# Early-fusion transformer block with a mixture of experts: expert weights in a fixed two-step rhythm, and what stood ahead of the first spread moved behind it

## The chip, the cores and the metric

One core of a Trainium2 chip runs the whole program. The metric is device time in microseconds (us) of one execution, taken as the median of the runs. The engines have short names here: PE (TensorE), DVE (VectorE), ACT (ScalarE), POOL (GpSimd) and SP (SyncE, which issues most of the DMAs).

## The reference, cut to what matters

```python
h = concat([cls, patches(x) @ W + b, txt])           # 16 images, 1 + 49 + 128 = 178 tokens of 192 channels
h = h + attention(layernorm(h))                      # 12 heads of 16 channels, softmax over 178 keys
y = layernorm(h)
g, idx = top_k(logits(y), 2)                         # router over 8 experts, two per token; energy and fatigue are a bias of it
W1 = w_fast1 + m_gate1 * w_slow1 + h_fast1           # 192 x 768, per expert
W2 = w_fast2 + m_gate2 * w_slow2 + h_fast2           # 768 x 192, per expert
out = h + sum over the two experts: gate * (square(relu(y @ W1 + b1)) @ W2 + b2)
```

All of it is float32.

## The kernel before

**Stages.** A prologue loads the images, cuts them into patches (seven columns w, each transposed on PE and multiplied with `tok_W`) and prepares the attention weights. Then `run_steps` runs a software pipeline over s = -2 ... 17. In step s the batch (image) f = s is projected to q, k and v; the scores of g = s - 1 are taken and their maxima found by DVE; the exponentials and values of bk = s - 2 are made by ACT and PE; r1 = s - 3 leaves attention and r0 = s - 4 goes through the router. After step 17 come 52 tiles of 128 token slots through the experts' two layers (lines 815 to 895 on PE), each added to the output by an indirect DMA of POOL (line 1798).

**Order.** Every engine runs its own list of instructions in the order of the code. A step has twelve sub-steps u on PE, ACT and DVE. In a step, SP loads the rows of `hA` and `hR`, waits for `qk_hi` and `qk_lo` and spreads them over `qpack` and `kdiag` (`spread_heads`, nine DMAs, lines 469 and 473), waits for the transposed maxima `mT` and sends them into two rows of `qpack` (line 526), and then loads expert weights (`load_weights`). The next step's first scores on PE (line 687) wait for the spread, its first transposed scores (line 701) for the maxima.

**Expert weights.** An expert's matrices are built in three transfers: `w_fast` into its place in `experts` (SP, `FAST_AT`), `h_fast` added there by an accumulating DMA of POOL (`hebb_up`, line 1669, and `hebb_down`, line 1677), and `w_slow` into the one staging tile `stage_s` (SP). DVE then adds `stage_s` times the gate (`combine_up`, `combine_down`, line 1244) at sub-step u = 8. "Up" is the first layer, a DMA of 128 rows by 768 and one of 128 by 384 (the tail, whose source has an outer dimension of two halves); "down" is the second. Dictionaries keyed by the step say when each is issued or used:

```python
HEBB_UP_AT = {1: 1, 2: 2, 3: 3, 6: 4, 9: 5, 12: 6, 15: 7}
SLOW_UP_AT = {0: 1, 2: 2, 4: 3, 7: 4, 10: 5, 12: 6, 14: 7}
UP_AT = {0: 0, 2: 1, 4: 2, 6: 3, 9: 4, 12: 5, 14: 6, 16: 7}
```

**POOL.** In a step POOL waits until the maxima have landed before it issues `hebb_up` or `hebb_down`; behind those stand, in an even step from 6 on, `slot_tokens` (line 1728), and then the reciprocal roots of both layer norms (`rsqrt`, lines 1655 to 1660), for which ACT's `normalize2` (line 963, u = 1 of the next step) waits. From step 7 on, each odd step begins on POOL with eight indirect DMAs that scatter token rows into the slots (`scatter`, line 1683).

**Warm products.** `keep_warm` on PE multiplies the identity with itself into a bank that nobody reads; 22 such products stand at the start of step 2. In the profile one product is two entries.

**Routing.** DVE picks the two experts in 17 small operations (`route`): numbers 0 to 7 at the end of an odd step, 8 to 16 in the even step after it, between the maxima.

Of the kernel before, what the change touches and what calls it, by code (L numbers as in the profile page):

```python
# [86 lines left out]
def build_program(nc, x, txt, tok_w, tok_b, cls, w_qkv, b_qkv, w_out, b_out, router_w, probe_w, router_emb,  # L87
# [3 lines left out]
    with ctx:  # L91
# [296 lines left out]
        def _(sp):  # L388
# [22 lines left out]
            sp.dma_start(mg[:, 0, :], m_gate1.rearrange("(a n) -> a n", a=1).to_broadcast([128, E])).then_inc(s_sm, 16)  # L411
            sp.dma_start(mg[:, 1, :], m_gate2.rearrange("(a n) -> a n", a=1).to_broadcast([128, E])).then_inc(s_sm, 16)
            sp.dma_start(empty[:], empty_slots).then_inc(s_sm, 16)
            sp.dma_start(hd3[:, 0, :], cls[0].to_broadcast([B, C])).then_inc(s_hd, 16)
# [484 lines left out]
        def _(act):  # L899
# [7 lines left out]
            act.wait_ge(s_x[0], 16)  # L907
            sc.dma_start(tokb, tok_b.rearrange("(a n) -> a n", a=1).to_broadcast([NTOK, C])).then_inc(s_tb, 16)
            for qk in range(2):
                for pp in range(2):  # L910
# [945 lines left out]
```

## Time and profile before

| | us |
|---|---|
| median of 3 runs | 720.09 |
| the three runs | 719.87, 720.09, 1050.24 |
| the profiled execution | 716.81 |
| its span, first to last instruction | 715.0 |

The profiled execution has 1.8 us around its span, and is 3.3 us under the median. PE is busy for 85% of the span, DVE for 58%, ACT for 42%, POOL for 40%. The 1050.24 us run is far from the other two and is left aside. In the trace, step 1 begins at 78.0 us, step 7 at 208.4, step 17 at 424.5, and the stage of the tiles at about 446; a step is taken to begin with PE's first score product of it.

### The profile page before, as it was taken

What the parts mean: (1) busy time and instruction counts of PE and PEld (TensorE: products, weight loads), DVE (VectorE), ACT (ScalarE), POOL (GpSimd) and SP (SyncE); (2) the same over time, 40 slices, a digit from 0 to 9 for tenths busy, and PEclk for the clock granted to TensorE, in tenths of its full rate; (3) what the DMA queues carried; (4) which work ended last, traced back from release to release, by engine and by line L of the source; (5) the groups of instructions that cost most, each with busy time, mean ns of one, the idle gap of its engine ahead of it and who ended that gap; (6) DMA issues with size and microseconds to landing.
All of it is one profiled execution on the core that took longest, in us unless ns stands there. A gap on an engine that the chain in (4) does not pass through costs nothing.

```text
span 715.0 us, 15146 instructions
## 1 busy us (share of the span) xinstructions
PE 607.9 (85%) x4492; PEld 504.5 (71%) x4493; DVE 415.5 (58%) x1200; ACT 303.7 (42%) x964; POOL 283.1 (40%) x390
## 2 busy tenths in 40 slices
PE   5843569979998979969897899997899999999991
PEld 5742466757666756747676557997889999999991
DVE  6330625456784858838665675765766555555551
ACT  1221114344562645536444353644445555554450
POOL 6030121034145364634736336367463333333332
PEclk8875565577995998979968786998999999999996
DMA  9483776874653673744666342133243232223321
GB/s 220 97 200 113 188 187 128 188 127 100 174 108 90 136 204 72 154 140 102 154 129 163 87 81 73 30 59 56 40 86 71 41 46 41 43 43 44 44 23 17
DMA packets 75769, 73.26 MB, mean 102 GB/s; under 512 B 17002, under 2 KB 64678, under 8 KB 75670
## 3 DMA queue, kind: packets, MB, share of 16 engines
q1 hardware_dynamic: 48664, 51.99, 27.6%
q0 software_dynamic: 25536, 19.66, 18.8%
q10 hardware_dynamic: 1508, 0.87, 0.6%
q8 instruction: 30, 0.49, 0.3%
q14 instruction: 31, 0.25, 0.1%
HBM read 44.72 MB, written 15.95 MB: 85 GB/s over the span
## 4 chain that ended last, share of the span: by engine, by line
PE 49%; DMA 20%; issue 8%; SPq 6%; DVE 6%; ACT 4%; another core or an unknown queue 3%; POOL 2%; POOLq 0%; DVEq 0%; ACTq 0%
DMA out_rows<-probs,gate_row 9%; PE pQ L841 8%; PE pQ L719 6%; PE pS L830 4%; PE pS L687 4%; PE pV L650 3%; PE pS L825 3%; PE pT L701 3%; PE pT L825 3%; DMA qpack<-mT 3%; DMA experts<-in_L_tok_W 3%; PE pT L599 2%; DMA experts<-in_L_ffn_h_fast 2%; DMA hA<-h_tokens 2%
## 5 line engine op out<-in xcount | busy, mean ns | idle before, releaser
L1014 ACT ACTIVATE probs<-pT 89x356 f32<-89x356 f32 x192 | 88.4, 463 | 171.6 <-PE pT L701 133.6
L1798 POOL DMA_INDIRECT out_rows<-probs,gate_row x52 | 87.2, 1676 | 138.2 <-DMA out_rows<-probs,gate_row 72.5
L1464 DVE TENSOR_REDUCE mx<-pS 89x2 f32<-89x356 f32 x192 | 95.8, 519 | 71.2 <-PE pS L687 44.2
L841 PE MATMUL pQ<-experts,vboth 128*128 x624 | 111.7, 328 | 1.3 <-DVE vboth L1562 1.3
L687 PE MATMUL pS<-kdiag,qpack 96*89 96x356 f32 x192 | 77.9, 410 | 41.0 <-DMA kdiag<-qk_lo 20.1
L841 PEld LDWEIGHTS pQ<-experts,vboth 128*128 128x128 f32 x624 | 101.1, 191 | 2.8 <-issue 2.2
L1558 DVE TENSOR_TENSOR vboth<-stage_s 128x384 f32<-128x384 f32 x104 | 57.9, 560 | 48.5 <-ACT stage_s L1081 43.9
L701 PE MATMUL pT<-qpack,kdiag 98*89 98x178 f32 x384 | 75.7, 292 | 7.1 <-DMA qpack<-mT 2.8
L701 PEld LDWEIGHTS pT<-qpack,kdiag 98*89 98x89 f32 x384 | 65.6, 189 | 14.4 <-issue 5.3
L719 PE MATMUL pQ<-probs,vboth 89*32 89x178 f32 x512 | 67.6, 391 | 9.5 <-ACT probs L1014 8.8
L1683 POOL DMA_INDIRECT slots<-slot_rows,rowi x64 | 64.9, 1013 | 23.7 <-issue 21.2
L687 PEld LDWEIGHTS pS<-kdiag,qpack 96*89 96x89 f32 x192 | 35.8, 189 | 52.8 <-DVE mx L1464 20.9
L825 PE MATMUL pS<-vboth,up_w 128*128 128x128 f32 x312 | 62.6, 283 | 6.9 <-issue 6.7
L999 ACT COPY vboth<-pX 128x128 f32<-128x128 f32 x52 | 13.8, 265 | 118.7 <-PE pX L671 111.5
L825 PE MATMUL pT<-vboth,up_w 128*128 128x128 f32 x312 | 61.1, 278 | 0.0
L1669 POOL DMA_DIRECT2D experts<-in_L_ffn_h_fast x16 | 19.5, 1362 | 95.5 <-DMA qpack<-mT 71.5
L1453 DVE COPY up_w<-experts 128x1158 f32 x52 | 40.4, 778 | 29.1 <-issue 28.3
L825 PEld LDWEIGHTS pS<-vboth,up_w 128*128 128x128 f32 x312 | 49.5, 194 | 10.1 <-issue 8.4
L719 PEld LDWEIGHTS pQ<-probs,vboth 89*32 89x32 f32 x512 | 27.1, 127 | 33.2 <-issue 12.9
L830 PE MATMUL pS<-sxt,up_w 64*128 64x128 f32 x312 | 49.2, 292 | 0.0
L830 PE MATMUL pT<-sxt,up_w 64*128 64x128 f32 x312 | 49.2, 292 | 0.0
L825 PEld LDWEIGHTS pT<-vboth,up_w 128*128 128x128 f32 x312 | 48.1, 195 | 0.0
(272 smaller groups left out, 1283.3 us busy)
## 6 DMA issues: line engine op xcount, KB each, us to landing
xs<-slots SPq DMA_DIRECT2D x52, 97.0 KB
experts<-in_L_ffn_w_fast SPq DMA_DIRECT2D x8, 576.0 KB
experts<-in_L_ffn_h_fast POOLq DMA_DIRECT2D x8, 576.0 KB, 13.8
stage_s<-in_L_ffn_w_slow SPq DMA_DIRECT2D x8, 576.0 KB, 5.5
qpack<-qk_hi SPq DMA_DIRECT2D x32, 133.5 KB
kdiag<-qk_hi SPq DMA_DIRECT2D x64, 66.8 KB
experts<-in_L_ffn_w_fast SPq DMA_DIRECT2D x8, 384.0 KB
experts<-in_L_ffn_h_fast POOLq DMA_DIRECT2D x8, 384.0 KB, 5.8
```

The lines of the kernel that those rows point to most:

```text
L687: mm(pS[u % 2][0:HT, 0:2 * T], qpack[g % NBUF][0:96, p, a * HT:(a + 1) * HT], kdiag[g % NBUF][0:96, :, p, :], start=True, stop=True).then_ ...
L701: last = mm(pT[u % 2][0:HT, hh * T:(hh + 1) * T], kdiag[bk % NBUF][0:98, hh, p, a * HT:(a + 1) * HT], qpack[bk % NBUF][0:98, p, :], start= ...
L719: last = mm(dst, vaug[bk % NBUF][:, a, h, :], probs[:, u % UR, hh, :], start=(a == 0), stop=(a == 1))
L825: mm(U[x_][par][:, p * 128:(p + 1) * 128], up_w[par][:, c0:c0 + 128], sxa[par], start=(p == 0), stop=False, skip_group_check=True)
L830: last = mm(U[x_][par][:, p * 128:(p + 1) * 128], up_w[par][rows, c0:c0 + 128], sxt[par][rows, :], start=False, stop=(p == 2), skip_group_ ...
L841: last = mm(pQ[:, 0:C], hid[par][:, k * 128:(k + 1) * 128], experts[:, bass.ds(ew, 1), c0:c0 + C].rearrange("p a w -> p (a w)"), start=(k ...
L1014: sc.activation(probs[:, u % UR].rearrange("p h t -> p (h t)"), pT[u % 2][0:HT, 0:2 * T], ACT.Exp).then_inc(ex_ok[u % UR], 1)
L1453: v.tensor_copy(up_w[par][:].unsqueeze(1), experts[:, bass.ds(e, 1), 0:UPC]).then_inc(w1_ok, 1)
L1464: v.tensor_reduce(mx[:, :, pp, a], pS[u % 2][0:HT, 0:2 * T].rearrange("p (h t) -> p h t", h=2), AX.X, ALU.max).then_inc(mx_ok[u % UR], 1)
L1558: v.tensor_tensor(hid[par][:, i * HH:(i + 1) * HH], r_, r_, ALU.mult).then_inc(hid_ok, 1)
L1683: g.indirect_dma_start(slots_dram, bass.IndirectOffsetOnAxis(ap=rowi[:, c, a:a + 1], axis=0), slot_rows[:, a, c, :], None).then_inc(sc_don ...
L1798: g.indirect_dma_start(out, bass.IndirectOffsetOnAxis(ap=gate_row[r][:, 1:2].bitcast(U32), axis=0), ygate[r % 2], None, compute_op=ALU.add ...
```

## The change

Expert e now takes two steps: `w_fast` in step 2e - 1, `hebb_up` and both parts of `w_slow` in step 2e, `hebb_down` and the first layer's combining in 2e + 1, the second layer's in 2e + 2. Expert 0 is combined in steps 1 and 2 and not in step 0. In the prologue, the loads of the attention weights and of the token bias move from ACT to POOL; the five small broadcasts (energy, fatigue, two gates, the empty row) move from SP's prologue behind the first spread, the fills of spare rows wait for them in step 1, and the 768 KB broadcast of `b2` moves from ahead of the first spread into step 3. In step 0 the rows of batch 2 are loaded behind the spread. 24 warm products are put behind the weights' transposes, 16 at the end of step 0. Routing operations 5 to 7 move from the odd step's end into the even step, and a maximum is taken ahead of a reciprocal.

```diff
-        FAST_AT = {0: 1, 1: 2, 2: 3, 5: 4, 8: 5, 11: 6, 14: 7}
-        HEBB_UP_AT = {1: 1, 2: 2, 3: 3, 6: 4, 9: 5, 12: 6, 15: 7}
-        HEBB_DOWN_AT = {1: 1, 3: 2, 4: 3, 7: 4, 10: 5, 13: 6, 16: 7}
...
+        FAST_AT = {2 * e - 1: e for e in range(1, E)}
+        HEBB_UP_AT = {2 * e: e for e in range(1, E)}
+        HEBB_DOWN_AT = {2 * e + 1: e for e in range(1, E)}
+        SLOW_UP_AT = {2 * e: e for e in range(1, E)}
+        SLOW_DOWN_AT = {2 * e: e for e in range(1, E)}
+        UP_AT = {2 * e + 1: e for e in range(E)}
...
+        DOWN_AT = {2 * e + 2: e for e in range(E)}
...
+        WARM_LN, WARM_SPREAD = 24, 16
...
-            sp.dma_start(b2_bc[:], b2.rearrange("(a e) n -> a (e n)", a=1).to_broadcast([128, E * C]).rearrange(
-                "p (e n) -> p e n", e=E)).then_inc(s_b2, 16)
-            sp.wait_ge(s_sm, 16 * small_loads)
-            sp.dma_start(h_dram[N:N + 8, :], empty[0:8, 0:C]).then_inc(s_hd, 16)
+            def load_small():
+
+                sp.dma_start(fe_in[:, 0:E], energy.rearrange("(a n) -> a n", a=1).to_broadcast([HT, E])).then_inc(s_sm, 16)
...
             def fill_rows():
 
+                sp.wait_ge(s_sm, 16 * small_loads)
+                sp.dma_start(h_dram[N:N + 8, :], empty[0:8, 0:C]).then_inc(s_hd, 16)
...
-                if on(a2) and a2 >= 2:
+                if on(a2) and a2 > 2:
                     load_hA(a2)
...
                     spread_heads(f)
+                if a2 == 2:
+                    load_hA(a2)
+                    load_small()
                 if s == 1:
                     fill_rows()
+                if s == 3:
+                    sp.dma_start(b2_bc[:], b2.rearrange("(a e) n -> a (e n)", a=1).to_broadcast([128, E * C]).rearrange(
+                        "p (e n) -> p e n", e=E)).then_inc(s_dummy, 16)
...
+            pe.wait_ge(emb_ok, GRID - 1)
+            keep_warm(WARM_LN, pT[1])
...
+                if s == 0:
+                    keep_warm(WARM_SPREAD, pT[1])
...
-                FIRST_HALF = ((), (), (), (), (), (), (), (), (), (), (0, 1, 2), (3, 4, 5, 6, 7))
-                SECOND_HALF = ((), (8, 9), (10, 11), (12,), (13, 14), (15, 16), (), (), (), (), (), ())
+                FIRST_HALF = ((), (), (), (), (), (), (), (), (), (), (0, 1), (2, 3, 4))
+                SECOND_HALF = ((5, 6), (7, 8), (), (9, 10), (11, 12), (13, 14), (15, 16), (), (), (), (), ())
...
-                    if u == 2 and on(r1):
-                        attended(r1, 1)
...
+                    if u == 2 and on(g):
+                        maximum(5)
+                    if u == 3 and on(r1):
+                        attended(r1, 1)
```

SP's list from the last of the prologue's row stores (`h_tokens<-experts`) to the end of step 0 and the start of step 1, before (`b_bc` is `b2`'s broadcast):

```order
L424 DMA h_tokens<-experts 7x1344 x16
L408 DMA stage_s<-in_L_ffn_w_slow 128x768
L408 DMA stage_s<-in_L_ffn_w_slow 128x1x384
L408 DMA stage_s<-in_L_ffn_w_slow 128x6x192
L428 DMA b_bc<-in_L_ffn_b 128x1536
L431 DMA h_tokens<-empty 8x192
L441 DMA hA<-h_tokens 96x192 x2
L469 DMA qpack<-qk_hi 32x2x534 x2
L473 DMA kdiag<-qk_hi 16x2x534 x4
L469 DMA qpack<-qk_lo 32x2x534
L473 DMA kdiag<-qk_lo 16x2x534 x2
L404 DMA experts<-in_L_ffn_w_fast 128x768
```

And now, to the same place (the weights of expert 1 that followed the spread are no longer there):

```order
L420 DMA h_tokens<-experts 7x1344 x16
L407 DMA stage_s<-in_L_ffn_w_slow 128x768
L407 DMA stage_s<-in_L_ffn_w_slow 128x1x384
L407 DMA stage_s<-in_L_ffn_w_slow 128x6x192
L470 DMA qpack<-qk_hi 32x2x534 x2
L474 DMA kdiag<-qk_hi 16x2x534 x4
L470 DMA qpack<-qk_lo 32x2x534
L474 DMA kdiag<-qk_lo 16x2x534 x2
L442 DMA hA<-h_tokens 96x192 x2
L426 DMA experts<-in_L_ffn_energy 89x8
L427 DMA experts<-in_L_ffn_fatigue 89x8
L428 DMA mg<-in_L_ffn_m_gate 128x8
```

The broadcast, the empty row and the load of `hA` stood ahead of the spread; now nothing but the staged weights does, and the small loads stand behind it.

POOL's list in the prologue, from the zeroing of `kdiag` to the first weights, before:

```order
L1646 MEMSET kdiag 98x2136 x3
L1647 MEMSET powers 89x2
L1648 MEMSET powers 89x2
L1783 DMA kdiag<-const_head_select 2x2136 x3
L1785 ISA
L1785 TENSOR_TENSOR experts<-experts,powers 8x1
L1669 DMA experts<-in_L_ffn_h_fast 128x768
```

And now:

```order
L1651 MEMSET kdiag 98x2136 x3
L1652 MEMSET powers 89x2
L1653 MEMSET powers 89x2
L1656 DMA experts<-in_L_tok_b 112x192
L1660 DMA experts<-in_L_attn_w_qkv 32x3x192 x4
L1661 DMA experts<-in_L_attn_w_qkv 96x2x192
L1795 ISA
L1795 TENSOR_TENSOR experts<-experts,powers 8x1
L1797 DMA kdiag<-const_head_select 2x2136 x3
L1801 DMA bqk<-in_L_attn_b_qkv 32x3x1 x4
L1681 DMA experts<-in_L_ffn_h_fast 128x768
```

Six transfers now stand between the zeroing and the small root (`experts,powers`), for which DVE waits ahead of its first patch.

## Rows read from the trace of the kernel before

**Rows 1.** Busy time by stage: stretch, length, engines' busy time, granted clock, DMA share, GB/s.

```profile
101.80:208.40 106.60, 100.32 (x660) 73.97 (x660) 65.70 (x179) 48.12 (x132) 29.61 (x52) 0.72 0.66 141
208.40:424.50 216.10, 184.71 (x1382) 136.10 (x1380) 143.52 (x444) 102.53 (x283) 105.31 (x191) 0.85 0.53 125
424.50:446.00 21.50, 20.93 (x123) 15.06 (x122) 12.44 (x39) 8.91 (x26) 12.85 (x20) 0.62 0.45 93
446.00:715.00 269.00, 246.62 (x2015) 228.91 (x2013) 155.12 (x440) 125.93 (x478) 114.49 (x97) 0.97 0.29 46
```

**Rows 2.** The same: step 1 in two, steps 3, 5, 14; odd 7 to 15; even 8 to 16.

```profile
88.90:95.70 6.80, 6.80 (x46) 6.67 (x44) 0.00 (x0) 0.51 (x2) 0.00 (x0) 0.73 0.76 194
...
78.00:88.90 10.90, 9.79 (x42) 8.36 (x43) 6.83 (x15) 2.70 (x7) 0.00 (x0) 0.50 0.75 214
...
123.40:147.10 23.70, 23.57 (x129) 17.48 (x127) 12.08 (x30) 8.63 (x23) 3.31 (x7) 0.57 0.71 169
...
173.60:190.40 16.80, 15.86 (x140) 11.98 (x138) 12.93 (x34) 9.77 (x28) 4.42 (x9) 1.00 0.68 149
...
358.30:380.80 22.50, 22.24 (x147) 16.90 (x145) 15.81 (x53) 11.44 (x31) 7.89 (x20) 0.70 0.54 113
...
sum 123.60, PE 98.28 PEld 71.95 DVE 68.44 ACT 48.36 POOL 71.25; mean PE 19.66 PEld 14.39 DVE 13.69 ACT 9.67 POOL 14.25
...
sum 92.50, PE 86.43 PEld 64.15 DVE 75.08 ACT 54.17 POOL 34.06; mean PE 17.29 PEld 12.83 DVE 15.02 ACT 10.83 POOL 6.81
```

**Rows 3.** SP's timeline, end of the prologue to step 1: start, length, instruction, count.

```profile
54.77 5.95 SPq L428 DMA_DIRECT2D b_bc<-in_L_ffn_b  x1
...
69.52 0.79 SPq L441 DMA_DIRECT2D hA<-h_tokens  x2
70.41 1.32 SPq L469 DMA_DIRECT2D qpack<-qk_hi  x2
...
86.95 1.28 SPq L469 DMA_DIRECT2D qpack<-qk_hi  x2
...
92.73 0.58 SPq L435 DMA_DIRECT2D slots<-empty  x1
...
95.33 1.86 SPq L526 DMA_DIRECT2D qpack<-mT  x2
```

**Rows 4.** ACT's and PE's timelines, steps 0 to 2; in brackets idle before, and its releaser.

```profile
56.94 0.41 ACT L1023 ACTIVATE qk_hi<-pR,bqk 128x178 fp32r<-128x178 f32 x1 [0.36 <-PE pR L734]
...
78.03 0.90 PE L687 MATMUL pS<-kdiag,qpack 96*89 96x356 f32 x2 [17.26 <-DMA kdiag<-qk_lo]
...
82.85 0.41 ACT L1023 ACTIVATE qk_hi<-pR,bqk 128x178 fp32r<-128x178 f32 x1 [0.89 <-PE pR L734]
...
101.77 0.60 PE L701 MATMUL pT<-qpack,kdiag 98*89 98x178 f32 x2 [2.76 <-DMA qpack<-mT]
```

**Rows 5.** The chain that ended last, prologue: start, length, what.

```profile
2.83 18.43 DMA experts<-in_L_tok_W
```

**Rows 6.** Last expert's first-layer transfer: its landing, and DVE and PE in step 16.

```profile
DMA to landing us min/median/max: 4.9/9.8/14.6
...
420.68 1.02 DVE L1244 SCALAR_TENSOR_TENSOR experts<-stage_s,mg,experts 128x768 f32<-128x768 f32 x1 [2.76 <-DMA experts<-in_L_ffn_h_fast]
...
422.29 0.34 PE L657 MATMUL pV<-hot,kon 89*89 89x32 f32 x2 [1.06 <-DVE hR L1300]
```

**Rows 7.** Timelines around the start of step 7 on POOL, ACT and PE.

```profile
207.44 2.43 POOL L1669 DMA_DIRECT2D experts<-in_L_ffn_h_fast  x2 [3.52 <-DMA qpack<-mT]
...
211.91 0.99 ACT L963 ACTIVATE xn<-hR,rs 89x192 f32<-89x192 f32 x2 [1.23 <-POOL rs L1660]
...
215.07 0.40 PE L687 MATMUL pS<-kdiag,qpack 96*89 96x356 f32 x1 [1.37 <-DVE mx L1464]
```

**Rows 8.** The scatters' line, and ACT's timeline in step 11.

```profile
L1683 POOL DMA_INDIRECT slots<-slot_rows,rowi x64: 904/922/1757, 214.9 to 534.3; - x64
...
311.75 0.46 ACT L1014 ACTIVATE probs<-pT 89x356 f32<-89x356 f32 x1 [6.16 <-remote]
```

More of the change, by code:

```diff
@@ L236, in build_program @@
         s_x = sems("s_x", 3)
-        s_tb, s_b2, patch_xa, patch_xv = (sem(n) for n in ("s_tb", "s_b2", "patch_xa", "patch_xv"))
+        s_tb, s_bq, patch_xa, patch_xv = (sem(n) for n in ("s_tb", "s_bq", "patch_xa", "patch_xv"))
         patch_tr, patch_ta, patch_tv, patch_mm, emb_ok = (sem(n) for n in (
@@ L367, in build_program @@
         b1_in = small[0:E * HC, 592:720]
-        small_loads = 9
+        small_loads = 5
         PRE_SS = 2
@@ L374, in build_program @@
         PRE_LO = (PRE_WR + 2, PRE_WR + 4)
-        PRE_V = PRE_LO[1] + 3
+        PRE_V = PRE_LO[1] + 1
         PRE_STAGE, PRE_T, PRE_G = 9, 5, 3
@@ L410, in _ @@
             load_fast(0)
[L411 to L414, printed above, removed]
             for w in range(GRID):
@@ L443, in load_hA @@
             def load_hA(b):
-                if b == 2:
-                    sp.wait_ge(s_hd, 16 * (B + 3))
+                if b in (2, B - 1):
+                    sp.wait_ge(s_hd, 16 * (B + 2 if b == 2 else B + 3))
                 sp.wait_ge(xn_ok, n(b, 2))
@@ L906, in _ @@
             sc.dma_start(b1_in, b1.rearrange("e (k p) -> (e k) p", p=128)).then_inc(s_rw, 16)
[L907 to L910, printed above, removed]
-                    src = w_qkv[(2 * qk + pp) * 96:(2 * qk + pp + 1) * 96, :].rearrange("(i x) c -> x i c", i=3)
-                    sc.dma_start(wqk_in[64 * qk + pp:64 * qk + 64:2, :, 0:C], src).then_inc(s_wq, 16)
-            sc.dma_start(wv_in[:, :, 0:C], w_qkv[2 * C:3 * C, :].rearrange("(g p) c -> p g c", p=96)).then_inc(s_wq, 16)
-            for qk in range(2):
-                for pp in range(2):
-                    src = b_qkv[(2 * qk + pp) * 96:(2 * qk + pp + 1) * 96].rearrange("(i x a) -> x i a", i=3, a=1)
-                    sc.dma_start(bqk[64 * qk + pp:64 * qk + 64:2].unsqueeze(2), src,
-                                 allow_slow_non_contiguous=True).then_inc(s_sm, 16)
             def split_patches(w):
@@ L936, in _ @@
                     split_patches(w + 2)
-                if w == 3:
+                if w == 4:
                     act.wait_ge(s_wq, 16 * 5)
@@ L1192, in _ @@
                     assert pre[0] == PRE_NT
-                if w == 3:
+                if w == 2:
                     dve.wait_ge(s_wo, 16 * 4)
@@ L1263, in _, with choice_bias @@
             o_blocks = o_tr.rearrange("p (b x) -> p b x", x=32)
+            def choice_bias():
+                dve.wait_ge(s_sm, 16 * small_loads)
+                pw(v.tensor_scalar(fe_in, fe_in, 0.1, None, ALU.mult))
+                pw(v.tensor_tensor(fe_in[:, 0:E], fe_in[:, 0:E], fe_in[:, E:2 * E], ALU.subtract))
+                pw(v.tensor_copy(bias_e[:], fe_in[:, 0:E].unsqueeze(1).to_broadcast([HT, 4, E])))
             def attended(b, i):
@@ L1535, in step @@
                         lists_soon(u - 9)
+                    if s == 1 and u == 8:
+                        choice_bias()
                     e = UP_AT.get(s)
@@ L1617, in _ @@
                 keep_gate_row(r, r, 0, False)
-            for i in range(8, 17):
+            for i in range(5, 17):
                 route(i, B // 2 - 1)
@@ L1649, in _ @@
             pool.wait_ge(g_pre, 2)
+            pool.wait_ge(s_x[0], 16)
+            pool.dma_start(tokb, tok_b.rearrange("(a n) -> a n", a=1).to_broadcast([NTOK, C])).then_inc(s_tb, 16)
+            for qk in range(2):
+                for pp in range(2):
+                    src = w_qkv[(2 * qk + pp) * 96:(2 * qk + pp + 1) * 96, :].rearrange("(i x) c -> x i c", i=3)
+                    pool.dma_start(wqk_in[64 * qk + pp:64 * qk + 64:2, :, 0:C], src).then_inc(s_wq, 16)
+            pool.dma_start(wv_in[:, :, 0:C], w_qkv[2 * C:3 * C, :].rearrange("(g p) c -> p g c", p=96)).then_inc(s_wq, 16)
             def rsqrt(mv, rs, mv_sem, pe_sem, pow_sem, b):
@@ L1781, in _ @@
             pool.wait_ge(g_pre, 2)
+            pool.wait_ge(v_pre, PRE_SS)
+            g.tensor_tensor(r_sc[:, 1:2], r_sc[:, 0:1], powers[0:E, 2:3], ALU.pow).then_inc(g_pre, 1)
             for i in range(NBUF):
                 pool.dma_start(kdiag[i][96:98], head_select).then_inc(s_zero, 16)
-            pool.wait_ge(v_pre, PRE_SS)
-            g.tensor_tensor(r_sc[:, 1:2], r_sc[:, 0:1], powers[0:E, 2:3], ALU.pow).then_inc(g_pre, 1)
+            for qk in range(2):
+                for pp in range(2):
+                    src = b_qkv[(2 * qk + pp) * 96:(2 * qk + pp + 1) * 96].rearrange("(i x a) -> x i a", i=3, a=1)
+                    pool.dma_start(bqk[64 * qk + pp:64 * qk + 64:2].unsqueeze(2), src,
+                                   allow_slow_non_contiguous=True).then_inc(s_bq, 16)
             hebb_up(0)
```

35 lines of the change are left out of this document (15 added, 20 removed).

## The prediction

> **What bounds the kernel now.** I read the stages first. The tiles take 269.0 us with PE at a granted clock of 0.97 and busy for 246.6, and the change puts nothing there, so they are costed at nothing. Steps 7 to 16 take 216.1 us, with a clock of 0.85, and steps 2 to 6 106.6, with 0.72 [rows 1]. The table by step shows the form of the loss: a step at clock 1.00 lasts 16.8 us (step 5), and one at 0.57 lasts 23.7 (step 3) with the same work on PE [rows 2]. The odd steps from 7 on, in which POOL scatters, last 24.7 on average (123.6 / 5), the even ones 17.5 but for step 14, which lasts 22.5: (92.5 - 22.5) / 4 = 17.5 [rows 2].
>
> Then I read what the start waits for. PE stands idle 17.26 us before the first score product, released at 78.03 by the spread [rows 4]. ACT has the first `qk_hi` ready at 56.94 + 0.41 = 57.35 [rows 4], but SP's queue holds the broadcast of `b2` (issue of 5.95 from 54.77), the empty row and the load of `hA` (issued at 69.52, behind the landing of that row), and only then the spread, at 70.41 [rows 3]. So PE waits for a queue and not for a result. In step 1 it is the same on a smaller scale: `qk_hi` is ready at 82.85 + 0.41 = 83.26 [rows 4], the spread goes out at 86.95, then come the fills (to `slots` at 92.73), and the maxima `mT` leave at 95.33 [rows 3] and release PE at 101.77 after an idle of 2.76 [rows 4].
>
> **The change part by part** (gains against the profiled execution's 716.81).
>
> *First spread, 12.3.* Nothing of the broadcast, the row or the load is ahead of it now. It can go out at 57.35 in place of 70.41: 13.1. From its issue to PE's start it took 78.03 - 70.41 = 7.6, so PE could start at 65.0. PE's own list ran until 78.03 - 17.26 = 60.8, and behind it stand 16 new warm products: 22 of them took 6.80 [rows 2], so 16 take 4.9 and end at 65.7. That is 0.75 past the spread (65.72 against 64.97): 13.06 - 0.75 = 12.3. The 24 others (7.4) stand where PE waits for the last patches and are costed at nothing; were there no wait, they would cost 7.4. Bounds 5 to 13.1.
>
> *Step 1, 3.7.* With `hA` of batch 2 behind the spread and not ahead of the next, SP is free when `qk_hi` is ready. From step 1's start to the transposed scores there were 101.77 - 78.03 = 23.7. Now: 5.2 to `qk_hi` (83.26 - 78.03), 5.8 for the spread's issue (92.73 - 86.95), 2.6 for the fills (95.33 - 92.73), 6.4 for the maxima's journey behind them (to 101.77): 20.0 [rows 3, 4]. The fills now wait for the small loads, with the maxima queued behind them on SP; these loads are issued most of a step earlier, so I cost the added wait at nothing. If they land late, the 3.7 goes. On the other side, the clock was 0.50 in the first half of step 1 [rows 2]; if the warm products hold it, up to half of that 9.79 of PE's work goes too. Bounds 0 to 8.6.
>
> *Prologue, 1.5.* ACT loses six transfers' issue and POOL gets it. Two issues of POOL took 2.43 [rows 7], so six take 7.3. The cost side: POOL's small root, and through it DVE's patch splits, now stand behind six issues (down to -7.3). The gain side: ACT splits patches that much earlier (up to +7.3). The chain of the prologue ran through `tok_W`, 18.43 long [rows 5], which SP issues and whose bytes don't change; so I stay near zero, a fifth of the upper end.
>
> The Trainium skill (DMA: Bandwidth & Descriptors, Issuing engines are not separate DMA queues) says that transfers started by ScalarE, SyncE or GpSimd run on the same 16 engines and interleave, so that another issuer saves only issue time. By that rule this term is 0 and the forecast 686.8; `tok_W`'s 18.43 [rows 5] fits it without proving it.
>
> *Steps 2 to 6, 10.3.* They lasted 106.6: step 2 21.6 (101.8 to 123.4), step 3 23.7, step 4 26.5 (147.1 to 173.6), step 5 16.8, step 6 18.0 (190.4 to 208.4) [rows 1, 2]. In steps 2 and 3, where two experts' weights were in flight (DMA share 0.71 in step 3), the clock stayed low. One expert per two steps halves that traffic. I leave step 2 at 21.6. Step 3 becomes warm, but the `b2` broadcast now stands between its spread and its maxima, as the fills did in step 2, where PE waited 2.76: 16.8 + 2.8 = 19.6 (if its whole issue of 5.95 showed: 22.8). Step 4 I put midway between cold and warm, (23.7 + 16.8) / 2 = 20.3. Steps 5 and 6 stay at 17.4 each. Sum 96.3, gain 10.3. No row shows the new rhythm, so the bounds are wide: -10 (DVE waits for `hebb_up` in steps 3 and 5, 2.76 each as in [rows 6], and `b2` shows in full) to +17 (all five warm).
>
> *Steps 7 to 16, 3.0.* The odd steps are set by the scatters (eight of 0.92 each on POOL) and by waits like ACT's 6.16 in step 11 [rows 8]. The change leaves those where they were: 123.6 stays. Among the even steps, 14 would fall from 22.5 to 17.5, since expert 7's `w_fast` and `w_slow` no longer meet in it: 5.0. Against it, `hebb_up` now stands in steps 8, 10 and 14 too, ahead of POOL's root; in step 6 its two issues took 2.43 from 207.44 and ACT then waited 1.23 for the root [rows 7]. Three such waits are 3.7. Between 5.0 and 1.3 I take 3.0. The routing operations that go to the even step and the maximum that goes ahead move under a microsecond of DVE within it, and DVE is busy for 15.0 of 18.5 there [rows 2]; nothing is added for them.
>
> *Step 17, 4.0.* Expert 7's first layer is combined in step 15, not in 16. DVE's wait of 2.76 and PE's gap of 1.06 behind it [rows 6], after which step 17 runs at 0.62 for 21.5 [rows 1], go: 21.5 - 17.5 = 4.0. Bounds 0 to 8.
>
> Sum: 12.3 + 3.7 + 1.5 + 10.3 + 3.0 + 4.0 = 34.8. 716.8 - 34.8 = 682.0 for such an execution; the median before is 3.3 over its profiled one, so I forecast 682.0 + 3.3 = 685.3.
>
> **The rivals.**
>
> *Slower side: the tail of `hebb_up` is late in every odd step.* Its issue comes 207.44 - 190.4 = 17.0 into an even step [rows 2, 7] and the slowest landing took 14.6 [rows 6]; with even steps of 17.5 it lands 14.1 into the odd step. In step 16 DVE came to the wait at 420.68 - 2.76 = 417.9, some 11 into the step if that lasted 17.5. If DVE comes that early in all seven odd steps, each costs 2.76 and leaves the next step at 22.5 in place of 17.5: 7 x 7.8 = 54, and 739. It decides where DVE reaches the wait before 14.1. For it: the landing is of one transfer, whatever the queue. Against: from 7 on the odd steps are 24.7 long and DVE's work is held back by the scatters; that leaves steps 3 and 5, which are in the bounds above. The Trainium skill (DMA: Bandwidth & Descriptors, Why a DMA increments its semaphore by 16 and not by 1) says that a transfer is spread over the largest number up to 16 that divides the slowest dimension of both its sides; the tail's source has two halves there, so two engines. The trace's spread of 4.9 to 14.6 [rows 6] agrees, and by that rule a quieter queue wouldn't shorten it.
>
> *The cold moves on.* `hebb_up` ahead of the root gives steps 9, 11 and 15 the start of step 7: a gap of PE of 1.37 [rows 7] and a low clock that runs on into steps 10, 12 and 16. Price: the 3.0 of that term, 3 x 1.4, and 3 x (24.7 - 17.5) = 21.6, together 28.7: 714, no change. For it: the same order stood ahead of step 7. Against: the odd steps without that order were no shorter on average.
>
> *The clock stays as it was.* The rhythm doesn't warm steps 2 to 4, nor 14 and 17, and `b2` shows: 10.3 + 3.0 + 4.0 + 2.8 = 20.1 more, 705. For it: the low clock in step 1 (0.50) preceded the weights.
>
> *The cold stretches vanish.* Steps 2 and 4 are warm too (21.6 - 17.4 and 20.3 - 17.4: 7.1), step 1 gains its 4.9, and each odd step goes midway to 17.5 (5 x 3.6 = 18): 30 less, 655.
>
> *The change doesn't do what it says:* the prologue is later by as much as the spread is earlier, and PE starts step 1 near 78: 685.3 + 12.3 = 698.
>
> **How the numbers follow.** Forecast 0.52; vanish 0.12; clock as it was 0.13; cold moves on 0.13; slower 0.07; prologue later 0.03. The forecast's own range is 672 to 700, from the bounds of its terms taken partly together. The range of 8 in 10 reaches to the neighbours: 658 to 714, which leaves out the slower rival, half of 714's and half of 655's, 0.07 + 0.065 + 0.06. About 2% of 720.09 is what a measurement of this kernel can tell from no change, so faster is under 705.7 and slower over 734.5. Faster: 0.52 + 0.12 + 0.03 + half of the 705 case, 0.74; same: the other half and the 714 case, 0.19; slower: 0.07.
>
> **What the changed kernel's profile would show.** SP's first spread near 57 and PE's first score product near 65 to 66; if that is at 78, the first term is wrong. `mT` of step 1 released PE some 20 after that. Steps 3 and 4 at a clock over 0.8; if it is under 0.7, the third rival holds. DVE's combining line without an idle of microseconds ahead of it in odd steps; with one in each, the slower rival holds. Step 17 near 17.5. The odd steps from 7 to 15 near 24.7 each; the tiles at 269. What would make the forecast wrong first is the clock, which sets 17 of the 35 us.

## The result: 2.6% faster, half of the forecast gain

| | before | after |
|---|---|---|
| median of the timed runs, us | 717.56 (10 runs) | 698.81 (10 runs) |
| ratio to before, 95% interval | 1 | 0.9742 (0.9705 to 0.9780) |
| profiled execution, span | 715.0 | 699.1 |

The forecast was 685.3, a gain of 34.8 on the profiled execution (a ratio of 0.952 to the median of 720.09); the runs gained 18.75, and the two profiled spans differ by 15.9. The ratios, here and below, leave out disturbed (slow) runs, and as the profiled executions of tail_split and old_routing were such runs, what is read from their steps is used only where other kernels' traces show it too. The stages of after, in the columns of [rows 1] (length, busy time of PE, PE's weight loads, DVE, ACT and POOL, granted clock, DMA share, GB/s):

```profile
86.30:197.00 110.70, 102.97 (x659) 75.64 (x659) 66.00 (x179) 48.26 (x132) 25.89 (x49) 0.71 0.61 140
197.00:407.00 210.00, 183.11 (x1381) 135.39 (x1379) 144.69 (x448) 102.38 (x283) 110.62 (x189) 0.85 0.64 146
407.00:429.40 22.40, 20.01 (x114) 14.02 (x113) 10.71 (x40) 8.14 (x23) 11.88 (x20) 0.62 0.24 61
429.40:699.10 269.70, 246.08 (x2024) 228.82 (x2022) 154.71 (x434) 126.62 (x481) 113.67 (x96) 0.97 0.28 45
```

Steps 2 to 6 (first line) are 4.1 longer than before, not 10.3 shorter; steps 7 to 16 are 6.1 shorter, step 17 is 0.9 longer, the tiles 0.7. Ahead of these lines lies the start: SP's queue, ACT and PE, to be read against [rows 3] and [rows 4].

```profile
57.27 1.32 SPq L470 DMA_DIRECT2D qpack<-qk_hi  x2
...
72.99 1.22 SPq L470 DMA_DIRECT2D qpack<-qk_hi  x2
...
80.53 0.42 SPq L436 DMA_DIRECT2D slots<-empty  x1
...
81.70 2.00 SPq L533 DMA_DIRECT2D qpack<-mT  x2
```

```profile
56.77 0.41 ACT L1021 ACTIVATE qk_hi<-pR,bqk 128x178 fp32r<-128x178 f32 x1 [0.36 <-PE pR L743]
...
67.28 0.56 PE L696 MATMUL pS<-kdiag,qpack 96*89 96x356 f32 x2 [1.38 <-DMA kdiag<-qk_lo]
...
86.30 0.40 PE L710 MATMUL pT<-qpack,kdiag 98*89 98x178 f32 x2 [1.25 <-DMA qpack<-mT]
```

The first spread goes out at 57.27, as forecast (57.35), and PE's idle of 17.26 is down to 1.38, with 5.5 us of new warm products ahead of it. But PE starts at 67.28 and not at 65.7: the spread took 10.0 from its first issue to PE's start, where it had taken 7.6. SP issues the 1152 KB of staged weights at 51.01 now, 6 us ahead of the spread; no run moved them, so whether they hold it back isn't shown.

In this trace the gain goes in steps 3 to 6, and the longest waits are in steps 3 and 5. DVE's two combining instructions there, and PE's first score product of step 6 (idle time and its releaser in brackets):

```profile
121.01 1.02 DVE L1239 SCALAR_TENSOR_TENSOR experts<-stage_s,mg,experts 128x768 f32<-128x768 f32 x1 [4.96 <-DMA experts<-in_L_ffn_h_fast]
...
167.53 1.02 DVE L1239 SCALAR_TENSOR_TENSOR experts<-stage_s,mg,experts 128x768 f32<-128x768 f32 x1 [6.70 <-DMA experts<-in_L_ffn_h_fast]
...
168.27 0.60 PE L696 MATMUL pS<-kdiag,qpack 96*89 96x356 f32 x1 [3.11 <-DMA kdiag<-qk_lo]
```

And the chain that ended last around step 5 (start, length, what):

```profile
146.20 0.64 POOL experts L1681
146.83 20.68 DMA experts<-in_L_ffn_h_fast
```

One transfer, the tail of `h_fast`'s first layer, takes 20.68 us and lasts from just ahead of step 5 to its end; its sister in step 3 takes 19.13. Steps 3 to 6 beside that:

```profile
100.10:122.60 22.50, 22.24 (x127) 16.14 (x127) 11.42 (x24) 8.32 (x22) 3.78 (x6) 0.62 0.79 183
122.60:148.90 26.30, 25.19 (x141) 18.54 (x139) 15.62 (x42) 10.02 (x28) 9.20 (x13) 0.61 0.55 121
148.90:168.30 19.40, 15.78 (x141) 11.97 (x139) 10.48 (x24) 10.07 (x29) 3.17 (x8) 0.95 0.75 182
168.30:197.00 28.70, 26.99 (x144) 20.03 (x144) 19.31 (x69) 11.28 (x30) 9.74 (x22) 0.56 0.45 95
```

Step 6, which was warm and 18.0 long before, is 28.7 at 0.56 now. From step 7 on the picture is the other way round; the sums of the odd steps 7 to 15, then of the even steps 8 to 16 (before: 123.6 and 92.5 [rows 2]):

```profile
sum 126.40, PE 102.82 PEld 75.37 DVE 67.34 ACT 48.43 POOL 78.84; mean PE 20.56 PEld 15.07 DVE 13.47 ACT 9.69 POOL 15.77
...
sum 83.60, PE 80.29 PEld 60.02 DVE 77.35 ACT 53.95 POOL 31.78; mean PE 16.06 PEld 12.00 DVE 15.47 ACT 10.79 POOL 6.36
```

The even steps gained 8.9, the odd ones lost 2.8. Near the start of step 11, and likewise of 9, 13 and 15, the gap of [rows 7] stands: ACT waits for POOL's root, DVE for ACT, PE for DVE. One line of each engine's timeline:

```profile
284.31 0.99 ACT L961 ACTIVATE xn<-hR,rs 89x192 f32<-89x192 f32 x2 [1.06 <-POOL rs L1672]
...
286.26 0.71 DVE L1472 SCALAR_TENSOR_TENSOR qk_lo<-pX,bqk,qk_hi 128x178 fp32r<-128x178 f32 x2 [1.63 <-ACT qk_hi L1021]
...
287.46 0.40 PE L696 MATMUL pS<-kdiag,qpack 96*89 96x356 f32 x1 [1.37 <-DVE mx L1464]
```

### The profile page after: what moved, and what is told of

Read it like the earlier page. It is cut to its first block, busy times and chain, and to the rows that moved or that the text cites. A ratio compares the mean times of both kernels' runs of the same rounds, so it can differ in the third digit from the quotient of the medians.

```text
span 699.1 us, 15309 instructions
## 1 busy us (share of the span) xinstructions
PE 617.4 (88%) x4572; PEld 514.3 (74%) x4573; DVE 413.8 (59%) x1200; ACT 303.6 (43%) x964; POOL 289.5 (41%) x400
## 4 chain that ended last, share of the span: by engine, by line
PE 37%; DMA 31%; issue 9%; DVE 6%; SPq 5%; another core or an unknown queue 4%; ACT 3%; POOL 3%; POOLq 0%; DVEq 0%; ACTq 0%
DMA out_rows<-probs,gate_row 19%; DMA experts<-in_L_ffn_h_fast 6%; PE pQ L728 5%; PE pV L659 5%; PE pQ L852 4%; PE pS L696 3%; PE pT L710 3%; DMA experts<-in_L_tok_W 2%; SPq L474 2%; PE pT L606 2%; DVE mx L1464 2%; PE pS L841 2%; PE pS L836 2%; DMA qpack<-mT 2%
## 5 line engine op out<-in xcount | busy, mean ns | idle before, releaser
L728 PE MATMUL pQ<-probs,vboth 89*32 89x178 f32 x512 | 67.5, 389 | 16.5 <-ACT probs L1012 15.2
L710 PE MATMUL pT<-qpack,kdiag 98*89 98x178 f32 x384 | 74.3, 287 | 4.2 <-DMA qpack<-mT 1.8
L1695 POOL DMA_INDIRECT slots<-slot_rows,rowi x64 | 63.7, 996 | 23.7 <-issue 21.3
L710 PEld LDWEIGHTS pT<-qpack,kdiag 98*89 98x89 f32 x384 | 64.1, 185 | 11.7 <-issue 4.2
L696 PEld LDWEIGHTS pS<-kdiag,qpack 96*89 96x89 f32 x192 | 35.2, 185 | 26.6 <-DVE mx L1464 14.4
L659 PE MATMUL pV<-wout,work 128*89 128x192 f32 x192 | 48.6, 421 | 0.0
```

What stands on the lines that cost most here:

```text
L659: last = mm(pV[0:HT, a_ * C:(a_ + 1) * C], o_nrm[:, gg, a_ * HT:(a_ + 1) * HT], wout[:, gg, :], start=(gg == 0), stop=(gg == 2))
L696: mm(pS[u % 2][0:HT, 0:2 * T], qpack[g % NBUF][0:96, p, a * HT:(a + 1) * HT], kdiag[g % NBUF][0:96, :, p, :], start=True, stop=True).then_ ...
L710: last = mm(pT[u % 2][0:HT, hh * T:(hh + 1) * T], kdiag[bk % NBUF][0:98, hh, p, a * HT:(a + 1) * HT], qpack[bk % NBUF][0:98, p, :], start= ...
L728: last = mm(dst, vaug[bk % NBUF][:, a, h, :], probs[:, u % UR, hh, :], start=(a == 0), stop=(a == 1))
L1695: g.indirect_dma_start(slots_dram, bass.IndirectOffsetOnAxis(ap=rowi[:, c, a:a + 1], axis=0), slot_rows[:, a, c, :], None).then_inc(sc_don ...
```

## The experiments

Ratios are to the kernel before, run beside each group of kernels on the same chip. There are twelve kernels, each with one trace. "After" is the changed kernel. At any moment the granted clock is 0.50 (1.2 GHz) or 1.00 (2.4 GHz), and figures between are averages; a step is called cold where it averages near 0.6, warm where it is near 1.00. Step lengths not shown as lines are from PE's first score product of a step to that of the next.

**tail_split.** The tail is issued as two transfers of 64 rows.

```diff
-for dst, src in expert_loads(expert(e), h_fast1, h_fast2, e)[0:2]:
+(d0, s0), (d1, _) = expert_loads(expert(e), h_fast1, h_fast2, e)[0:2]
+for dst, src in ((d0, s0), (d1[0:64], A[CA:C, 0:HH]), (d1[64:128], A[CA:C, HH:2 * HH])):
```

> The changed kernel, with the accumulating transfer of the first layer's tail (h_fast into 128 rows of 384) issued as two of 64 rows each, nothing else. Theory: steps 2 to 6 kept no gain because that tail landed 19.8 and 20.7 us after its issue, DVE waited 5.0 and 6.7 us for it in steps 3 and 5, and steps 4 and 6 ran at a granted clock of 0.61 and 0.56. Then the tail lands under 10 us after its issue, both waits fall under 1 us, steps 4 and 6 (26.3 and 28.8) fall to 18 to 21, and the time is 682 to 690. Rival: the low clock there comes from the traffic of weights and b2; then the waits go, steps 4 and 6 stay over 25, and the time is 694 to 700.

687.10, ratio 0.9524 (0.9438 to 0.9610). That is inside the expected 682 to 690. Both of DVE's waits are gone, and the tails land at most 10.4 us after the issue of the first of the three transfers (last completion event; up to 21.3 in after; from step 6 on, part of the events is missing in both traces). Steps 2 to 6:

```profile
79.65:102.44 22.79, 21.08 (x118) 14.35 (x116) 9.92 (x22) 8.46 (x22) 0.66 (x1) 0.57 0.42 106
102.44:126.64 24.20, 24.07 (x129) 17.87 (x127) 13.50 (x33) 8.63 (x23) 5.23 (x9) 0.56 0.69 172
126.64:142.81 16.17, 15.68 (x140) 11.92 (x138) 13.16 (x33) 9.75 (x28) 4.96 (x10) 1.00 0.72 150
142.81:165.68 22.87, 20.31 (x140) 15.30 (x138) 13.24 (x37) 9.90 (x28) 8.66 (x13) 0.78 0.61 150
165.68:182.74 17.06, 16.46 (x147) 12.55 (x145) 16.05 (x56) 11.26 (x31) 7.23 (x18) 1.00 0.82 183
```

Steps 4 and 6 are 16.2 and 17.1 at full clock, in place of 26.3 and 28.7 (in loads_on_act, below, they are short with the tail whole). A gain that wasn't expected comes with it: step 1 starts at 63.4 and not 67.3. That holds in the other kernels too: 63.2 to 64.0 in the four with this tail alone split, 66.5 to 67.9 in five with it whole (after, late_combine, root_first, old_routing and loads_on_act), and 60.4 and 61.4 in the two with all tails split. A loss stays: steps 2 and 3 are cold here, after PE waited 1.71 for the maxima that stand behind step 1's fills.

**late_combine.** The first layer is combined one step later.

```diff
-UP_AT = {2 * e + 1: e for e in range(E)}
+UP_AT = {2 * e + 2: e for e in range(E)}
```

> The changed kernel, with each expert's first layer combined one step later (in 2e + 2 and not 2e + 1), nothing else. Theory: DVE's waits for the tail in steps 3 and 5 go, and with them the low clock in steps 4 and 6: 684 to 692. Rival (traffic sets the clock): 695 to 701, with steps 4 and 6 still over 25. If the tail itself, and not DVE's wait for it, holds back other transfers, PE's gap of 3.11 ahead of step 6 stays while DVE's wait is gone.

700.42, ratio 0.9720 (0.9647 to 0.9793): as after. DVE waits for the tail in no step, and the time is no shorter for it: steps 4 and 6 are 23.1 and 25.5 long, and step 6 begins with a gap for the spread as in after, of 2.02 in place of 3.11.

```profile
173.09 0.40 PE L696 MATMUL pS<-kdiag,qpack 96*89 96x356 f32 x1 [2.02 <-DMA kdiag<-qk_lo]
```

So my first theory, that DVE's wait did the harm, falls as a whole cause. What tail_split took away and late_combine left is the tail itself. The spread's time from its first issue to its last completion event, by the step that sends it, shows how others fare beside it (steps 7 and 9 are left out, as most of their events are missing):

| step | 0 | 1 | 2 | 3 | 4 | 5 | 6 | 8 |
|---|---|---|---|---|---|---|---|---|
| before | 7.6 | 11.6 | 11.4 | 10.7 | 10.5 | 10.4 | 9.6 | 7.5 |
| after | 10.0 | 8.7 | 8.6 | 13.0 | 8.3 | 14.0 | 8.1 | 8.8 |
| late_combine | 12.7 | 9.5 | 8.4 | 11.1 | 8.8 | 12.0 | 7.9 | 9.1 |
| tail_split | 8.2 | 8.8 | 8.3 | 8.8 | 9.0 | 9.6 | 9.5 | 9.1 |
| split_all (below) | 7.6 | 8.8 | 8.1 | 8.9 | 8.3 | 8.1 | 8.7 | 7.5 |

In after the late spreads are those of steps 3 and 5, in which a tail is under way; in tail_split they are within 10, with all tails split within 9. Over all traces of the new rhythm, the spreads of steps 3 and 5 take 10.0 to 14.0 with the tail whole and 8.1 to 11.6 with it split. So the tail goes with late spreads, but it is not alone: split_root, with the split tail, has 11.0 and 11.3 there.

**root_first.** POOL's roots ahead of its weights, to take away PE's gap of 1.37 near the start of the odd steps.

```diff
-hebb()
-if on(k):
-    slot_tokens(k)
 if on(r1):
     rsqrt2(r1)
 if on(p2):
     rsqrt1()
+hebb()
+if on(k):
+    slot_tokens(k)
```

> The changed kernel, with POOL's reciprocal roots ahead of hebb_up, hebb_down and slot_tokens in each step, nothing else. Theory: in steps 9, 11, 13 and 15 ACT's wait of 1.1 to 1.8 us for the root, and behind it PE's gap of 1.37 and the fall of the clock, come from hebb_up's two issues (2.4 us) ahead of the root; they go, each of these steps is 2 to 4 us shorter, and the time is 683 to 692. Rival: the odd steps are set by the scatters, and what is gained at their start is given back before their end: 696 to 701 with odd steps of 24 to 26.

727.18, ratio 1.0119 (1.0051 to 1.0187): about 1% longer than the kernel before, and neither of the expected outcomes. The gap is gone, but the weights leave later, and DVE now waits for the tail in six steps (the idle time of line 1239, us in total and times):

```profile
  DMA experts<-in_L_ffn_h_fast: 49.0, 6
```

**split_root.** The edits of tail_split and root_first together.

> The changed kernel with both edits: the tail's accumulating transfer as two of 64 rows, and POOL's roots ahead of the weights. Roots first alone made DVE wait 4.8 to 9.7 us for the tail in the odd steps and left the even steps behind them at 22 to 27. Theory: that wait, and not the order of the roots as such, made it slow; with the tail landing within 10 us of its issue the waits fall under 1.5 us, the even steps are back at 17, and the odd steps keep what roots first gave them (22.8 to 23.4 in place of 26 to 27), 3 each in 9, 11, 13, 15: 672 to 682. Rival: issuing the weights late costs by itself (they meet the next step's spread), even steps over 20: over 695.

704.36, ratio 0.9859 (0.9785 to 0.9933). The waits are gone (one of 1.1 is left), which is worth 1.0119 - 0.9859 = 2.6% of the kernel before, some 18 us: so much of root_first was the tail. But it is still 3.4% above tail_split, and my theory failed there: the rival's figure is the right one. The sums of its odd and even steps, 7 to 16:

```profile
sum 113.30, PE 83.89 PEld 60.97 DVE 69.42 ACT 48.35 POOL 76.78; mean PE 16.78 PEld 12.19 DVE 13.88 ACT 9.67 POOL 15.36
...
sum 112.56, PE 111.00 PEld 83.82 DVE 78.47 ACT 55.02 POOL 37.59; mean PE 22.20 PEld 16.76 DVE 15.69 ACT 11.00 POOL 7.52
```

The odd steps gained what was hoped (113.3 against 126.4 in after), and the even ones lost 29 (112.6 against 83.6). One of each, from the same view:

```profile
221.87:244.87 23.00, 16.87 (x141) 12.13 (x139) 14.18 (x41) 9.87 (x28) 15.86 (x25) 0.90 0.71 171
...
244.87:271.09 26.22, 26.09 (x147) 19.94 (x145) 16.29 (x54) 11.59 (x31) 8.06 (x18) 0.57 0.51 113
```

The low clock has moved from the odd step to the even one. In after it falls early in the odd steps from 9 on, in or behind the gap of 1.37, and is up again when the even step begins; without that gap it falls near the odd step's end, inside a gap of 2.8 to 6.8 us (after has one of 1.9 to 5.1 in four of these steps). There PE waits for ACT, and ACT for products whose completion comes late while POOL scatters: in split_root's step 7 one that by the trace ends at 190.68 raises its semaphore at 196.81. The clock then stays low through most of the even step, where PE has the most to do. Why the completions are late, and why the second fall lasts longer, isn't settled.

**rhythm_alone.** The kernel before with the new tables of the weights' steps, `FAST_AT` to `DOWN_AT`.

```diff
-HEBB_UP_AT = {1: 1, 2: 2, 3: 3, 6: 4, 9: 5, 12: 6, 15: 7}
+HEBB_UP_AT = {2 * e: e for e in range(1, E)}
...
```

> The kernel before, with only the tables of the weights' steps from the change (two steps per expert); prologue, warm products and routing as before. Theory: the gain of 18.7 is the earlier start (10.8), step 1 (4.7) and the even steps from 8 on (8.9), less what steps 2 to 6 and 17 gave back; the rhythm alone then brings the even steps' 9 and the waits of steps 3 and 5: 708 to 716, start of step 1 at 78. Rival: the rhythm brings nothing and the even steps' gain came from the routing and the maxima: 716 to 725.

713.62, ratio 0.9920 (0.9881 to 0.9959): 0.8 of the 2.6%. Its start is that of before, with the same idle:

```profile
78.31 0.90 PE L687 MATMUL pS<-kdiag,qpack 96*89 96x356 f32 x2 [17.18 <-DMA kdiag<-qk_lo]
```

Its even steps 8 to 14 are 18.0 each at full clock, step 14 among them, which was 22.5. So the rhythm is what mends step 14. But its five even steps together are no shorter than before's 92.5, as step 16 is 20.7 and not 17.0:

```profile
sum 92.65, PE 85.40 PEld 63.38 DVE 78.61 ACT 54.06 POOL 35.25; mean PE 17.08 PEld 12.68 DVE 15.72 ACT 10.81 POOL 7.05
```

**old_routing.** The change with the routing, maxima and reciprocal in the old order.

```diff
-MAXIMA = ((0, 1), (2,), (3, 4), (), ...)        FIRST_HALF = (..., (0, 1), (2, 3, 4))
+MAXIMA = ((0, 1), (2,), (3, 4), (5,), ...)      FIRST_HALF = (..., (0, 1, 2), (3, 4, 5, 6, 7))
```

> The changed kernel with the order of the routing operations, of the maxima and of the reciprocal as before. The rhythm alone gave even steps of 18.0, the whole change 17.1. Theory: the 0.9 is what the new order of DVE's operations gives: even steps of 17.8 to 18.2, in all 3 to 5 us more, 701 to 705. Rival: it comes from elsewhere (the start, the traffic), even steps 17.1, 697 to 701.

704.95, ratio 0.9823 (0.9737 to 0.9910), an interval that overlaps after's; the steps tell more. Its even steps 8 to 14 are 17.8 to 18.0 as in rhythm_alone, against 16.8 to 17.1 in after (16.7 to 17.1 in all eight kernels with the new order and POOL's order unchanged): 0.9 each belongs to the new order. Step 16 is 21.0 here, 20.7 in rhythm_alone and 15.5 in after, but also 20.8 in two kernels below that have the new order, so it isn't put down to it.

**no_warm.** The change without the 24 and 16 products.

```diff
-WARM_LN, WARM_SPREAD = 24, 16
+WARM_LN, WARM_SPREAD = 0, 0
```

> The changed kernel without the 24 and 16 new warm products. Forecast: they stand in waits and cost nothing on the path; whether they hold the clock is open. If they do nothing: step 1 starts at 66 to 67.5 and the time is 697 to 701. If they hold the clock up: step 1 (17.4) is 19 or more, and the stretch before it starts 1 to 2 us later or not, total 700 to 706. If they stood in the way: start before 66, under 697.

705.27, ratio 0.9862 (0.9794 to 0.9930): the products gain, about 1.2%. PE stands idle for 11.77 ahead of the projection (4.67 in after), the clock is 0.56 in step 1 (0.70) and step 1 lasts 19.4 (17.4). Step 1 starts at 70.95; but POOL's first weights had left 2.6 later than in after before any of these products could run, so not all of the 3.7 is theirs.

**split_root_late.** As split_root, with the fills behind step 1's maxima and `b2` in step 8.

```diff
-if s == 1:          # ahead of the maxima
-    fill_rows()
-if s == 3:
+if s == 8:
     sp.dma_start(b2_bc[:], ...
...
+if s == 1:          # behind the maxima
+    fill_rows()
```

> As the last, and in addition the fills of spare rows behind step 1's maxima and the broadcast of b2 in step 8 in place of 3. With the tail split, PE still waited 1.71 for the maxima of step 1 behind the fills, the clock fell 1.2 us later, and steps 2 and 3 lasted 22.8 and 24.2 at 0.57. Theory: that gap starts the low stretch; with the maxima ahead of the fills it is under 0.5, and steps 2 and 3 last 16 to 19: 9 to 13 us under split_root. Rival: the low stretch comes from what PE does at 0.5 in step 1 (few products, waits of DVE and ACT), and steps 2 and 3 stay over 21: within 3 us of split_root.

698.84, ratio 0.9755 (0.9659 to 0.9851): 1% under split_root, some 7 us where 9 to 13 were expected, with intervals that overlap. PE's gap for step 1's maxima is gone, step 3 is cold (23.0) as it was.

**split_all, split_fills, split_all_fills.** The tails of all three transfers split; the fills behind the maxima with `h_fast`'s alone split; both.

```diff
-return ((dst[:, 0:H], A[0:CA, :]), (dst[:, H:H + HH], tail), ...
+return ((dst[:, 0:H], A[0:CA, :]), (dst[0:64, H:H + HH], A[CA:C, 0:HH]), (dst[64:128, H:H + HH], A[CA:C, HH:2 * HH]), ...
```

The edit of the fills is that of split_root_late, with `b2` left in step 3.

> The changed kernel with the tail of all three first-layer transfers (w_fast, h_fast, w_slow) as two of 64 rows each. Theory: the tails from a source of two halves hold few engines for long, and what is queued behind them there (the spread, the maxima, the rows of hA) lands late; with h_fast's alone split the time was 687.1 and the start 63.4. If the other two tails do the same harm: 678 to 685, spreads landing within 8 us of their first issue in steps 1 to 6. Rival: only the accumulating one is slow and DVE's wait for it was all: 685 to 691.

> The changed kernel with h_fast's tail split, and the fills of spare rows behind step 1's maxima. With the tail split alone PE waited 1.71 for these maxima, and steps 2 and 3 lasted 22.8 and 24.2 at 0.57. Theory: the gap goes and step 2 lasts under 17: 679 to 685. Rival: the low clock comes a step later all the same, as step 3 did with the fills moved and the roots first (23.0): 685 to 690.

> Both edits together. If they add up: 672 to 680. If the clock falls somewhere else instead: 683 to 690.

689.28, ratio 0.9560 (0.9518 to 0.9601); 687.37, ratio 0.9539 (0.9507 to 0.9572); 682.29, ratio 0.9457 (0.9419 to 0.9495). Each alone gives nothing over tail_split, as their rivals had it. Together they have the lowest time of all, and the interval lies under those of split_all and split_fills; it lies inside tail_split's, so the 0.7% against that one is not resolved. The 682.29 is just over the range expected if the edits add up and just under the other. PE's wait for step 1's maxima suggests why they need each other, split_all first, then split_all_fills:

```profile
78.08 0.40 PE L709 MATMUL pT<-qpack,kdiag 98*89 98x178 f32 x2 [3.37 <-DMA qpack<-mT]
```

```profile
77.53 0.34 PE L709 MATMUL pT<-qpack,kdiag 98*89 98x178 f32 x2
...
109.90 0.60 PE L709 MATMUL pT<-qpack,kdiag 98*89 98x178 f32 x2 [1.98 <-DMA qpack<-mT]
```

Steps 3 and 4 of split_all_fills:

```profile
90.98:107.53 16.55, 15.15 (x127) 11.02 (x127) 12.79 (x33) 8.61 (x24) 4.03 (x7) 1.00 0.94 214
107.53:135.28 27.75, 25.65 (x139) 19.28 (x139) 13.94 (x34) 9.83 (x28) 9.20 (x13) 0.57 0.60 140
```

With all tails split alone, step 1 is so short (13.9) that the fills hold the maxima for 3.37, and steps 2 and 3 are cold. With both, steps 2 and 3 are warm (13.7 and 16.5), and one cold step is left, step 4, at whose start PE waits 1.98 for maxima that stand on SP behind the `b2` broadcast.

**loads_on_act.** The change with the token bias and `w_qkv` issued by ACT again.

```diff
-pool.dma_start(tokb, tok_b...).then_inc(s_tb, 16)     # and the five of w_qkv
+sc.dma_start(tokb, tok_b...).then_inc(s_tb, 16)
```

> The changed kernel with the loads of the token bias and of w_qkv issued by ACT again. The forecast gave this part 1.5 us, the page's rule on issuers 0; the two traces show the first layer-norm product of the projection at 51.2 before and 51.0 after. If the rule holds: 697 to 701, that product at 50 to 52. If POOL's issue is worth 1.5: 699 to 703, the product at 52 to 53.

701.20, ratio 0.9754 (0.9709 to 0.9800), against after's 0.9742: no difference is seen, but one of 1.5 us, 0.2%, could not be. The projection's first product is at 52.30:

```profile
52.30 0.41 PE L641 MATMUL pX<-kon,xn 89*128 89x89 f32 x1 [5.23 <-ACT xn L1040]
```

Time and product both fall in the second range, the one for an issue worth 1.5. Before and rhythm_alone, where ACT issues these loads too, have the product at 51.22 and 51.57; after, late_combine, root_first and old_routing, whose prologue is the same, have it at 51.04, 48.04, 49.57 and 48.06, and no_warm at 55.96. So POOL's issue may bring the product forward, or the traces merely differ; no total shows that it pays.

The trace holds a warning as well. Its steps 2 to 6, and then 7 to 16 (after: 110.70 and 210.00):

```profile
87.60:187.70 100.10, 97.03 (x660) 71.41 (x660) 65.33 (x179) 48.28 (x132) 25.61 (x45) 0.74 0.64 153
187.70:406.13 218.43, 188.12 (x1381) 138.66 (x1379) 144.53 (x448) 102.94 (x283) 115.53 (x193) 0.83 0.62 141
```

The tail is whole here, yet step 2 is the cold one (23.1), DVE then comes late enough to wait only 0.7 and 0.9, and steps 4 and 6 are warm (16.5 and 17.1). Steps 7 to 16 are 8.4 longer. Which early steps are cold differs between traces of kernels that differ only in who issues six loads, so the total is what to compare.

## Why the prediction was right, and where it wasn't

The side and the range held, the size was near the edge: just over half of the gain. That the range held is in part luck: steps 2 to 6 and step 17 missed by 14.4 and 4.9, and what steps 7 to 16 gave over the forecast came in part from what it had set at nothing. The time is also that of the last rival (698), but not by its way: PE starts step 1 at 67.28 and not near 78. By the steps of the sum, from the two profiled executions (steps 2 to 6 begin with the first transposed scores of step 2):

| term | forecast | measured | from |
|---|---|---|---|
| first spread | 12.3 | 10.6 | PE's start 78.03 to 67.28, less the prologue's 0.2 |
| step 1 | 3.7 | 4.7 | 23.7 to 86.30 - 67.28 = 19.0 |
| prologue | 1.5 | 0.2 | projection's first product at 51.22 and 51.04 |
| steps 2 to 6 | 10.3 | -4.1 | 106.6 to 110.7 |
| steps 7 to 16 | 3.0 | 6.1 | 216.1 to 210.0 |
| step 17 | 4.0 | -0.9 | 21.5 to 22.4 |
| tiles | 0 | -0.7 | 269.0 to 269.7 |

**Steps 2 to 6 are the step that failed.** The sum took 10.3 and left the tail's lateness to the lower bound, priced at DVE's 2.76 twice. (The bound of -10 isn't what its two prices give: 10.3 - 5.5 - 3.2 = 1.6.) The tail landed later than [rows 6] had shown, 19.1 and 20.7 against 14.6. That row covers only the transfers of one of two semaphores; by the events of the other, tails of before already took 15.9 to 18.2. DVE waited 11.7 and not 5.5, and beside the tail the spread was late, up to 14.0 us in step 5, which the forecast didn't have.

tail_split shows by its removal that the tail costs 2.2% (0.9524 against 0.9742), late_combine that DVE's wait isn't enough to explain it; that the late spread is the rest fits the table but isn't shown apart. How much of it falls in steps 2 to 6 varies: they last 99.6 to 113.6 us in the seven traces of the new rhythm with the tail whole and 91.0 to 101.0 in the six with it split. The forecast had 96.3.

**The slower rival had the right transfer, in two steps and not in seven.** It named the place, the reason against it and the two steps left over; its price, DVE's wait, is not the whole cost, as late_combine shows. Where the odd steps were shortened and the issue made later, in root_first, it came true in six steps, and the kernel's time rose to about 1% over that of before. The Trainium skill (DMA: Bandwidth & Descriptors, Why a DMA increments its semaphore by 16 and not by 1) says that the engines of a transfer are the largest number up to 16 that divides the slowest dimension of both its sides; by it two engines carry the tail with two halves, and 16 each the two of 64 rows. The trace agrees: of the 32 completions of after's second pair of transfers (issued at 146.20) 30 were in by 12.0 us and two came at 19.4 and 21.3, while split, all were in by 10.4. The prediction went on that a quieter queue wouldn't shorten this; but the same whole tail landed between 13.4 and 21.8 us after the pair's issue, so the shape alone doesn't set it.

**Step 17 failed too.** The forecast put its low clock down to DVE's wait of 2.76 and PE's gap of 1.06 [rows 6]. Both are gone, and the clock falls at 408.8 all the same, with gaps of 0.39 and 0.45 only on PE around it. It was 0.59 to 0.68 in step 17 of every kernel run. The wait wasn't the cause; what is stays open.

**Steps 7 to 16 came out better than forecast.** Of the even steps' 8.9, step 14 gave 5.4, near the 5.0 forecast (4.5 of it in rhythm_alone). The routing order, which the forecast had set at nothing, is worth 0.9 a step against old_routing. Step 16 gave 1.5; its 15.5 isn't traced to one part. Against it the odd steps lost 2.8. The gap of 1.37 that the rival of moving cold expected stands in steps 9, 11, 13 and 15, and the clock falls in or behind it; but the cold didn't run into the even steps, which are at 1.00.

**The prologue's** 1.5 is not settled: the pair of traces above gives 0.2, but traces of the same prologue differ by 3, and the totals of loads_on_act and after can't tell 1.5 from nothing. The Trainium skill (DMA: Bandwidth & Descriptors, Issuing engines are not separate DMA queues) says that transfers run on the same 16 engines whoever starts them; the equal totals, 0.9754 and 0.9742, agree with it. The price of 7.3 for six issues was too high, as it added up entries that overlap: they took 3.4 us on POOL (10.93 to 14.32). The warm products, set at nothing in the sum, are worth about 1%: without them the clock is lower through step 1.

## What to carry to other kernels

In this kernel a transfer of 192 KB whose source has two halves landed up to 21 us after its issue, and cutting it in two gained 2.2%, though taking away the wait for it gained nothing: before moving a transfer nearer to its user, look at its slowest landing, at those of every semaphore, and at what else is under way then, and try cutting a slow one. A gap of an engine is not a cost by itself where the clock is at stake: taking one away moved the low clock to a step with more work and lost. Compare totals, since which early step is cold changes from one trace to the next.

## What the runs showed that was not expected

The low clock follows PE's gaps loosely. In split_root's step 6 it falls at 155.0, and in after's step 17 at 408.8, with no gap of PE over 0.5 us in the 5 us before; in after's step 2 it stays up through a gap of 1.25 at 86.30. And the larger of the two first-layer transfers isn't the slow one: the tail of 192 KB took 20.7 us, while 30 of the 32 completions of it and of the 384 KB issued just ahead of it were in by 12.0.
